# Attention scores: four key tiles as one block, q_low with k_high in two half arrays, the maximum's row in four quarter arrays

**Profiler page.** The page is one execution under the profiler, slowest core; times in us unless marked ns, Lnnn a source line. Parts: engine busy times, 40 slices in busy tenths (PEclk is TensorE's granted clock), DMA queues, the critical chain, the costliest instruction groups (busy, mean ns, idle before and its releaser), DMA issues.

```text
span 1870.2 us, 27485 instructions
## 1 busy us (share of the span) xinstructions
PE 1720.3 (92%) x9592; PEld 806.7 (43%) x9592; DVE 1190.3 (64%) x1599; ACT 718.6 (38%) x916; POOL 1305.4 (70%) x628
## 2 busy tenths in 40 slices
PE   4767999799869999999999999999999999999987
PEld 2666999566523333333333333333333333333334
DVE  6999455655655656656665665666566666666671
ACT  3000000233235454444454444554454454444532
POOL 5887333311228888888886887888688888888880
PEclk8889999799979999999999999999999999999999
DMA  2000100000000001001000100100010010010001
GB/s 68 35 17 1 36 27 22 18 26 17 9 6 4 4 4 29 4 4 26 4 7 5 27 4 4 26 7 4 5 27 4 4 28 5 4 26 4 4 1 46
DMA packets 22706, 28.03 MB, mean 15 GB/s; under 512 B 4144, under 2 KB 16688, under 8 KB 22576
## 3 DMA queue, kind: packets, MB, share of 16 engines
q1 hardware_dynamic: 22144, 26.17, 5.1%
q10 hardware_dynamic: 432, 0.21, 0.0%
HBM read 17.85 MB, written 4.33 MB: 12 GB/s over the span
## 4 chain that ended last, share of the span: by engine, by line
PE 70%; DVE 20%; issue 7%; ACT 1%; DMA 1%; POOL 1%; DVEq 0%; SPq 0%; POOLq 0%; ACTq 0%
PE ps L1203 20%; PE ps L1168 10%; PE ps L1172 9%; PE ps L1185 8%; DVE cmax L852 5%; PE ps L1113 3%; DVE sub L698 2%; PE ps L1212 2%; PE ps L1057 2%; PE ps L1049 2%; PE ps L1220 2%; PE ps L1066 2%; PE ps L1234 2%; DVE qlm L865 2%; DVE kv L698 2%
## 5 line engine op out<-in xcount | busy, mean ns | idle before, releaser
L467 POOL TENSOR_TENSOR acc<-acc,pr 128x1024 f32<-128x1024 f32 x384 | 911.9, 2375 | 171.5 <-ACT pr L572 146.0
L852 DVE TENSOR_REDUCE cmax<-ps 128x1 f32<-128x1024 f32 x512 | 626.1, 1223 | 464.5 <-PE ps L1185 462.6
L572 ACT ACTIVATE pr<-ps 128x1024 f32<-128x1024 f32 x512 | 496.6, 1021 | 575.4 <-PE ps L1172 569.8
L1203 PE MATMUL ps<-pr,vt 128*64 128x512 f32 x2048 | 496.4, 605 | 12.7 <-DVE osum L873 12.7
L1168 PE MATMUL ps<-qhh,khl 128*128 128x512 f16 x1024 | 394.0, 385 | 5.8 <-issue 5.8
L1172 PE MATMUL ps<-qlm,kh 65*128 65x512 f16 x1024 | 391.8, 383 | 0.0
L1185 PE MATMUL ps<-khh,qhh 64*128 64x512 f16 x1024 | 202.3, 391 | 22.3 <-DVE cmax L852 19.1
L1203 PEld LDWEIGHTS ps<-pr,vt 128*64 128x64 f32 x2048 | 129.7, 136 | 213.2 <-issue 175.9
L467 POOL TENSOR_TENSOR acc<-pr 128x1024 f32<-128x1024 f32 x64 | 150.2, 2347 | 60.2 <-ACT pr L572 59.2
L1185 PEld LDWEIGHTS ps<-khh,qhh 64*128 64x128 f16 x1024 | 49.7, 93 | 314.7 <-DVE cmax L852 179.8
L1168 PEld LDWEIGHTS ps<-qhh,khl 128*128 128x128 f16 x1024 | 100.5, 98 | 158.8 <-issue 66.9
(11 more groups left out here) (160 smaller groups left out, 2002.6 us busy)
## 6 DMA issues: line engine op xcount, KB each, us to landing
share<-inverses SPq DMA_DIRECT2D x16, 512.0 KB, 6.0
qhh<-qhh SPq DMA_DIRECT2D x64, 64.0 KB, 1.9
scratch<-ukk SPq DMA_DIRECT2D x4, 768.0 KB, 4.6
sub<-scratch SPq DMA_DIRECT2D x32, 96.0 KB, 2.3
ew<-in_ew SPq DMA_DIRECT2D x24, 128.0 KB, 2.2
x<-in_x SPq DMA_DIRECT2D x4, 256.0 KB, 4.8
out<-x SPq DMA_DIRECT2D x4, 256.0 KB, 2.2
wq<-in_wq SPq DMA_DIRECT2D x1, 512.0 KB, 5.1
```

What stands on the lines that cost most here:

```text
L467: nc.gpsimd.tensor_tensor(acc[:, c % 2, :, :], first, pr[:, j, :, :], ALU.add).then_inc(pool_acc, 1)
L572: nc.scalar.activation(pr[:, j, :, :], ps[:, 2 * (j % 2):2 * (j % 2) + 2, :], ACT.Exp).then_inc(p_ready, 1)
L852: V.tensor_reduce(cmax[:, c % 2, i // 2, i % 2:i % 2 + 1], ps[:, MX:MX + 2, :].rearrange("p b c -> p (b c)"), AX.X, ALU.max).then_inc(mx_f ...
L1203: last = mm(ps[DK * a:DK * (a + 1), OB, :], vt[:, t, :], pr[:, t // 2, a, :], start=(t < 2), stop=(t >= KT - 2))
```

**Timings so far.**

| | us |
|---|---|
| median of 3 runs | 1872.02 |
| lowest, highest | 1870.53, 1876.27 |
| the profiled execution: its time | 1871.94 |
| its span, first to last instruction | 1870.2 |
| TensorE busy in the span | 1720.3 (92%) |
| GpSimd busy | 1305.4 (70%) |
| VectorE busy | 1190.3 (64%) |
| ScalarE busy | 718.6 (38%) |

**Reference program.**

```python
def _L1_attn_ref(x, Wq, bq, Wk, bk, Wv, bv, Wo, bo):
    D_MODEL, H, DK, DV = (128, 16, 64, 64)
    B, S, _ = x.shape
    q = (x @ Wq + bq).reshape(B, S, H, DK)
    k = x @ Wk + bk
    v = x @ Wv + bv
    scores = jnp.einsum('bshd,btd->bhst', q, k) / np.sqrt(DK).astype(x.dtype)
    w = jax.nn.softmax(scores, axis=-1)
    out = jnp.einsum('bhst,btd->bshd', w, v).reshape(B, S, H * DV)
    return out @ Wo + bo
...
x = x + _L0_attn_ref(_layernorm(x, axis=-1), ...)
x = x + _L0_ffn_ref(_layernorm(x, axis=-1), ...)
x = x + _L1_attn_ref(_layernorm(x, axis=-1), ...)
x = x + _L1_ffn_ref(_layernorm(x, axis=-1), ...)
```

**Change tried.** The scores of four key tiles are made as one block: four full products (khl with qhh), then four products of k_high with q_low, each in one half of the array's rows, two side by side, then four products of one row each (64.0 with the negated maximum), each in one quarter of the rows, all four side by side. For this, k_high (kh2) and q_low (qll) are held in both halves, q_low by a DMA per head; the maximum's row stands at partitions 0, 32, 64 and 96 (mrow), for which VectorE writes each maximum into four columns of a zeroed tile m16w and the transposes take 128 columns instead of one. The waits for q_low and for the maximum's row stand between the parts of the block, and the two releases to ScalarE come after the second and fourth of the last four matmuls.

```diff
+            def double_low(turn, c):
+                sp.wait_ge(ql_ready, turn * HEADS + c + 1)
+                sp.dma_start(qll[DK:2 * DK, c % RING, :], qll[0:DK, c % RING, :]).then_inc(ql_doubled[c % 2], 16)
...
-            nc.gpsimd.memset(kh1[DK:DK + 1, :], MSPLIT).then_inc(klm_ones, 1)
-            pool.wait_ge(klm_ones, 1)
+            nc.gpsimd.memset(split64[:, :], MSPLIT)
+            nc.gpsimd.memset(m16w[:, :, :], 0.0).then_inc(m_zeroed, 1)
...
-            nc.gpsimd.tensor_copy(kh1[0:DK, :], khl[0:DK, :]).then_inc(klm_ones, 1)
+            nc.gpsimd.tensor_copy(khl[0:DK, :], kh2[0:DK, :]).then_inc(kh_copied, 1)
...
-                nc.scalar.activation(khl[0:DK, BT * b:BT * (b + 1)], ps[0:DK, b, :], ACT.Identity,
-                                     bias=bk2[0:DK, 0:1]).then_inc(kh_ready, 1)
+                nc.scalar.activation(kh2[:, BT * b:BT * (b + 1)], bank(b), ACT.Identity,
+                                     bias=bk2[:, 0:1]).then_inc(kh_ready, 1)
...
             def place_max(turn, c):
                 act.wait_ge(tr_ready, turn * HEADS + c + 1)
-                nc.scalar.activation(qlm[DK:DK + 1, c % RING, :], small16[DK:DK + 1, 0:BT],
-                                     ACT.Copy).then_inc(t2_ready, 1)
+                nc.scalar.activation(mrow[:, :], small16[:, 0:BT], ACT.Copy).then_inc(t2_ready, 1)
...
-                V.tensor_reduce(m16[:, :], cmax[:, c % 2, :, :], AX.X, ALU.max, negate=True).then_inc(rowmax_ready, 1)
+                V.tensor_reduce(m16[:, :], cmax[:, c % 2, :, :], AX.X, ALU.max, negate=True).then_inc(rowmax, 1)
+                dve.wait_ge(rowmax, turn * HEADS + c + 1)
+                V.tensor_copy(m16w[:, :, :].rearrange("p t (r e) -> p t r e", e=QW)[:, :, :, 0],
+                              m16[:, :].unsqueeze(2).broadcast_to([P, TPB, P // QW])).then_inc(rowmax_ready, 1)
...
-            def scores(turn, c, j):
-                keys = [slice((2 * j + a) * P, (2 * j + a + 1) * P) for a in range(2)]
+            def scores(turn, c, g):
+                keys = [slice((4 * g + t) * P, (4 * g + t + 1) * P) for t in range(4)]
                 slot = c % RING
-                if j >= 2 or c > 0:
-                    pe.wait_ge(p_ready, turn * (HEADS * STEPS) + c * STEPS + j - 1)
-                for a in range(2):
-                    dst = bank(2 * (j % 2) + a)
-                    mm(dst, khl[:, keys[a]], qhh[:, slot, :], start=True, stop=False)
-                    if j == 0 and a == 0:
-                        pe.wait_ge(ql_ready, turn * HEADS + c + 1)
-                        pe.wait_ge(t2_ready, turn * HEADS + c + 1)
-                    last = mm(dst, kh1[:, keys[a]], qlm[:, slot, :], start=False, stop=True)
-                last.then_inc(st_ready, 1)
+                for t in range(4):
+                    if t % 2 == 0 and (g > 0 or c > 0):
+                        pe.wait_ge(p_ready, turn * (HEADS * STEPS) + c * STEPS + 2 * g - 1 + t // 2)
+                    mm(bank(t), khl[:, keys[t]], qhh[:, slot, :], start=True, stop=False)
+                if g == 0:
+                    pe.wait_ge(ql_doubled[c % 2], turn * (8 * HEADS) + 16 * (c // 2 + 1))
+                for t in range(4):
+                    half = slice(DK * (t % 2), DK * (t % 2) + DK)
+                    mm(bank(t), kh2[half, keys[t]], qll[half, slot, :], start=False, stop=False)
+                if g == 0:
+                    pe.wait_ge(t2_ready, turn * HEADS + c + 1)
+                for t in range(4):
+                    row = slice(QW * t, QW * t + 1)
+                    last = mm(bank(t), split64[row, :], mrow[row, :], start=False, stop=True)
+                    if t % 2 == 1:
+                        last.then_inc(st_ready, 1)
...
-                    last = nc.tensor.transpose(small16[DK:DK + 1, t * P:(t + 1) * P], m16[:, t:t + 1], ident16[:, :])
+                    last = nc.tensor.transpose(small16[:, t * P:(t + 1) * P], m16w[:, t, :], ident16[:, :])
...
                 scores(turn, c, 0)
-                scores(turn, c, 1)
...
-                scores(turn, c, 2)
-                scores(turn, c, 3)
+                scores(turn, c, 1)
...
-                scores(turn, c, 4)
-                scores(turn, c, 5)
+                scores(turn, c, 2)
...
-                scores(turn, c, 6)
-                scores(turn, c, 7)
+                scores(turn, c, 3)
```

More of the change, by code:

```diff
@@ L149, in build @@
         khl = sb("khl", [P, T], F16)
-        kh1 = sb("kh1", [DK + 1, T], F16)
+        kh2 = sb("kh2", [P, T], F16)
+        split64 = sb("split64", [P, P], F16)
         khh = sb("khh", [P, T], F16)
@@ L153, in build @@
         qhh = sb("qhh", [P, RING, BT], F16)
-        qlm = sb("qlm", [DK + 1, RING, BT], F16)
+        qll = sb("qll", [P, RING, BT], F16)
+        mrow = sb("mrow", [P, BT], F16)
         pr = sb("pr", [P, STEPS, 2, BT])
@@ L163, in build @@
         m16 = sb("m16", [P, TPB], F16)
+        m16w = sb("m16w", [P, TPB, P], F16)
         ffT = sb("ffT", [P, 2, FF // P, BT])
@@ L184, in build @@
          bo_added, q_psum, qh_ready, ql_ready, st_ready, p_ready, pv_done, pool_acc, mx_ready, mx_free,
-         rowmax_ready, tr_ready, t2_ready, o_copied, o_added, den_psum, den_added, rden_ready, rden_out,
+         rowmax, rowmax_ready, tr_ready, t2_ready, o_copied, o_added, den_psum, den_added, rden_ready, rden_out,
          share_in, normed, pj_psum, ot_ready, tp_psum, wo_added, b2_added, ff_psum, ff_ready,
-         fo_psum, fo_added, y_out, klm_ones, wq_scaled) = (sem(n) for n in """
+         fo_psum, fo_added, y_out, kh_copied, m_zeroed, wq_scaled) = (sem(n) for n in """
             w_first w_in consts pool_step dve_step xn_ready xnT_psum xnT_ready var_ready rstd_ready ab_exp
@@ L193, in build @@
             down_psum down_added kp_psum kh_ready kl_ready vp_psum v_ready bo_added q_psum qh_ready ql_ready
-            st_ready p_ready pv_done pool_acc mx_ready mx_free rowmax_ready tr_ready t2_ready o_copied o_added
+            st_ready p_ready pv_done pool_acc mx_ready mx_free rowmax rowmax_ready tr_ready t2_ready o_copied o_added
             den_psum den_added rden_ready rden_out share_in normed pj_psum ot_ready tp_psum wo_added
-            b2_added ff_psum ff_ready fo_psum fo_added y_out klm_ones wq_scaled""".split())
+            b2_added ff_psum ff_ready fo_psum fo_added y_out kh_copied m_zeroed wq_scaled""".split())
         x_in = [sem(f"x_in{b}") for b in range(NB)]
@@ L200, in build @@
         q_doubled = [sem(f"q_doubled{b}") for b in range(2)]
+        ql_doubled = [sem(f"ql_doubled{b}") for b in range(2)]
         block = ctx.enter_context(nc.Block())
@@ L311, in head @@
                     double_query(turn, c + 3)
+                    double_low(turn, c + 2)
+                    double_low(turn, c + 3)
                 if c >= GROUP and c % GROUP == 0:
                     share_reciprocals(turn * 2 + c // GROUP - 1)
+            def double_low(turn, c):
+                sp.wait_ge(ql_ready, turn * HEADS + c + 1)
+                sp.dma_start(qll[DK:2 * DK, c % RING, :], qll[0:DK, c % RING, :]).then_inc(ql_doubled[c % 2], 16)
             double_query(0, 0)
             double_query(0, 1)
+            double_low(0, 0)
+            double_low(0, 1)
             attention(sp, head)
@@ L841, in _ @@
                 cols = slice(BT * b, BT * (b + 1))
-                V.scalar_tensor_tensor(khl[DK:2 * DK, cols], ps[DK:2 * DK, b, :], bk2[DK:2 * DK, 0:1], khl[0:DK, cols],
+                V.scalar_tensor_tensor(khl[DK:2 * DK, cols], ps[DK:2 * DK, b, :], bk2[DK:2 * DK, 0:1], kh2[DK:2 * DK, cols],
                                        ALU.add, ALU.subtract).then_inc(kl_ready, 1)
@@ L859, in row_max @@
                     dve.wait_ge(tr_ready, turn * HEADS + c)
-                V.tensor_reduce(m16[:, :], cmax[:, c % 2, :, :], AX.X, ALU.max, negate=True).then_inc(rowmax_ready, 1)
+                V.tensor_reduce(m16[:, :], cmax[:, c % 2, :, :], AX.X, ALU.max, negate=True).then_inc(rowmax, 1)
+                dve.wait_ge(rowmax, turn * HEADS + c + 1)
+                V.tensor_copy(m16w[:, :, :].rearrange("p t (r e) -> p t r e", e=QW)[:, :, :, 0],
+                              m16[:, :].unsqueeze(2).broadcast_to([P, TPB, P // QW])).then_inc(rowmax_ready, 1)
             def low_query(turn, c):
                 dve.wait_ge(qh_ready, turn * HEADS + c + 1)
-                V.scalar_tensor_tensor(qlm[0:DK, c % RING, :], ps[head_rows(c), SM, :],
+                V.scalar_tensor_tensor(qll[0:DK, c % RING, :], ps[head_rows(c), SM, :],
                                        bq[:, c % HEADS:c % HEADS + 1], qhh[0:DK, c % RING, :], ALU.add,
@@ L947, in _ @@
             dve.wait_ge(bo_added, 1)
+            dve.wait_ge(m_zeroed, 1)
             low_query(0, 0)
@@ L1308, in _ @@
             pe.wait_ge(kl_ready, NB)
-            pe.wait_ge(klm_ones, 2)
+            pe.wait_ge(kh_copied, 1)
             attention(pe, head)
```

**Forecast.** TensorE was taken to bound the attention. Losses of 20 us less 5 us won on the blocks gave 15 us lost, less 3 for what is hidden: 1884 us predicted, range 1856 to 1908.

**Outcome.** The kernel now needs 6.6% more time.

The changed kernel takes 1997.19 us (median of 4; 1987.91 to 2000.13) against 1871.28 us for the kernel before in the same comparison: ratio 1.0658, 95% interval 1.0622 to 1.0693. The forecast was 1884 us, with a range up to 1908. The profiled execution took 1998.6 us, with a span of 1996.8 us.

What follows compares the result with a forecast made beforehand.

Steps and rivals of the forecast that it cites:

- TensorE is the bound, and its order of work decides: In the attention, TensorE is busy 294.68 of 300 us, so its time per block of four key tiles counts.
- VectorE and GpSimd have room: In the attention, where the whole change acts, VectorE, ScalarE and GpSimd were all taken to have room beside TensorE.
- A block of four tiles costs 1.84 us after, against 1.86 before: TensorE's score blocks: seven slots instead of eight, two new shape changes costing 0.20 us; 0.02 x 256 = 5 us won.
- Quarters start a few hundredths apart, 8 us: In each block's four quarter-array matmuls on TensorE, staggered starts were to lose 0.03 x 256 = 8 us.
- Transposes with 128 columns instead of one, 6 us: The maximum's transposes on TensorE load 128 columns, an estimated 0.1 us more a head, 6 us lost.
- The queries' projection behind quarters, 3 us: The query projection on TensorE follows quarter instead of full arrays: 32 x 0.10 = 3 us lost.
- The VectorE copy between maximum and transposes, 3 us: The added VectorE copy ahead of TensorE's transposes was to lose 3 us in all.
- The later release of the first exponential hides behind 2.5 us of other work: ScalarE's first exponential is released later; about 2.5 us of other TensorE work was to hide this.
- The sum of separate terms: Over the attention, losses of 20 us less 5 won give 15 us lost, with 3 taken off for what is hidden.
- The way to the other side, loads hidden between halves and quarters, 1836 us: In each block, hidden loads would return 0.10 us at two places, 51 us, giving about 1836 us; faster overall had 0.24.

**Why the prediction was wrong in size: VectorE was held by GpSimd's sums.**

The forecast was 12 us slower and the measured loss is 126 us (1997.2 us against 1871.3, 6.6%): the direction was right, for the wrong reasons. The main cause is that two VectorE instructions on TensorE's path are held while GpSimd adds: the copy of the maxima, which the change put there, and a multiply which the change made longer. The added copy is the larger: with the copy written as a reduction over one element, and all else kept, the kernel took 1905.6 us, and with it folded into the reduction ahead of it 1895.3 us, so the copy and its step cost 102 us. Of the other 24 us the cause is the later release of ScalarE, which moves GpSimd's sums against VectorE: in the kernel before, that alone gave 1902.2 us against 1868.7, with the same 24 us more in the step ahead of a head's first rough pair and 9 us elsewhere. And with GpSimd's sums cut to 8 of 512 columns, which leaves out the denominators of the rest, the whole changed kernel, copy and late release included, took 1869.3 us in one run, against 1871.5 for the kernel before.

- **TensorE is the bound, and its order of work decides.** Right. It was busy 294.7 of 300 us before.
- **VectorE and GpSimd have room.** This premise failed. It took each engine's share by itself, but GpSimd was busy 254.5 of those 300 us, nearly always with a sum, and what VectorE does during a sum can be held by it: 56 of the 64 copies met one.
- **A block of four tiles costs 1.84 us after, against 1.86 before, as each change between full, half and quarter arrays leaves a weight load of 0.10 us unhidden.** Right: 1.83 us in the trace, and the first weight load behind such a change starts at most 0.01 us ahead of its matmul. The Trainium skill, "TensorEngine Tiling (Array Packing)", section "Key Properties", says that a change of tiling mode drains TensorE; by that rule, the trace agrees, with 0.31 to 0.32 us from start to start across a change where 0.22 is usual.
- **Quarters start a few hundredths apart, 8 us.** Wrong, but small: all four start within 0.01 us, and this costs nothing.
- **Transposes with 128 columns instead of one, 6 us.** Wrong, small: one step between them is 0.056 us in both kernels, the load 96 ns against 83.
- **The queries' projection behind quarters, 3 us.** Right for the step into the projection, 7.4 us in all before and 10.2 after. The step between its two matmuls took another 2.8 us more (17.5 against 14.7), which had no term.
- **The VectorE copy between maximum and transposes, 3 us.** This step failed, and it is the one that made the forecast wrong: 102 us, not 3. The 3 us stood in the sum without a working and come to 0.05 us a copy. On its own a copy takes 0.20 us, but 56 of 64 copies start while GpSimd adds two tiles in SBUF, and each of these ends 0.06 us after that addition: 1.27 us in the mean, 2.19 at most. The Trainium skill, "SBUF — State Buffer", section "Who interferes with whom", says that VectorE's copies can enter a mode that needs the pair of ports it shares with GpSimd, that the second to start is then blocked until the first is done, and that a reduction never contends. The trace agrees: the copy takes up to 2.19 us, and a reduction that writes the same values to the same addresses takes 0.22 us, every time.
- **The later release of the first exponential hides behind 2.5 us of other work.** This step failed too. It looked only at whether TensorE would wait for ScalarE, and it did not. But the release sets when GpSimd's sums start, and they now start 0.87 us later against VectorE. The multiply of the outputs with the reciprocals, whose two inputs are in SBUF, had started 1.04 us into a sum and taken 1.90 us; it now started 0.17 us into one and took 2.76 (0.68 us alone). Behind it stand the last rough maximum and the next head's first rough pair on TensorE: 25 us more of waits (33.6 against 9.0). With the multiply moved to GpSimd and the maximum reduced into the wide tile these waits were gone, and the time was 1867.1 us.
- **The sum of separate terms.** The terms act on one another. The copy alone, in the kernel before, cost 40 us, the rest of the change without it 24 us; together they cost 126 us. Part of the difference is a longer hold: in the 28 heads without the multiply whose copy meets a sum, the copy started 1.26 us into it when added alone and 0.47 us in the changed kernel, and took 1.94 us instead of 1.15, so that TensorE waited 23 us more in all. The other part is the clock. A wait of 1.58 us was followed by a fall of the granted clock from 2.4 to 1.2 GHz, and from 600 us on 85.3 us of the attention ran at the lower level, against 13.7 before and 3.4 with the copy alone; by half of the extra time, 36 us over the kernel before. Of the 24 stretches at the lower level 15 begin behind two waits of one head, 1.0 to 1.2 us ahead of the first rough pair and 0.7 us ahead of the transposes; 8 begin behind one wait of 1.5 to 1.7 us ahead of the transposes, and one behind a wait of 2.7 us between two blocks of queries. Where only the wait ahead of the first rough pair was left (1.1 to 1.2 us, 24 times), one stretch followed with the copy written as a reduction, and none with the later release alone. Why some waits of one length are followed by the fall and others are not stays open.
- **The way to the other side, loads hidden between halves and quarters, 1836 us.** It did not come about. With the multiply moved to GpSimd and the maximum reduced into the wide tile, the kernel took 1867.1 us against 1868.7, and even those 1.6 us can't be put down to the array shapes, since moving the multiply takes 9 us of wait away that the kernel before has. The change between halves and quarters showed the same 0.32 us from start to start as the others.

**What to carry to other kernels.**

Before adding a small VectorE copy to the path of the bounding engine, look at what GpSimd does at that moment: beside GpSimd's additions in SBUF the copy, and the multiply with two inputs in SBUF, cost up to 2.1 us more here, nearly one whole GpSimd instruction of 2.4 us, while a reduction of the same values, and an addition with one input in PSUM, kept their own time. A change that shifts a release by some tenths of a microsecond moves the other engines against each other; check each pair that already shows a duration far above its work (1.90 us for a multiply that needs 0.68). Small half or quarter arrays pay only if the slots saved exceed the changes of shape that they add.

**What the runs showed of the hardware.**

- A VectorE copy of 128x16 float16 takes 0.20 us alone and up to 2.19 us beside GpSimd's additions of 128x1024 float32; as a reduction with the same output 0.22 us in both cases.
- A VectorE multiply of 128x512 float32 with both inputs in SBUF takes 0.68 us alone and 1.90 or 2.76 us beside such an addition, as it starts 1.04 or 0.17 us into it; it ends 0.55 us after the addition in both cases.
- Four matmuls in four quarters of the rows start within 0.01 us and together take the 0.22 us of one, plus 0.10 us for the change of shape.
- A VectorE addition of 64x512 float32 with one input in PSUM and one in SBUF takes 0.69 us each time, beside GpSimd's additions (34 of 64) or not.
